# Self-attention with the values as the stationary operand, the mask on TensorE, and another order of steps

### What is the reference?

```python
xn = (x - mu) * jax.lax.rsqrt(var + LN_EPS) * ln_gamma + ln_beta
q, k, v = heads(xn @ Wq + bq), heads(xn @ Wk + bk), heads(xn @ Wv + bv)
q, k = apply_rope(q), apply_rope(k)
scores = einsum('bhid,bhjd->bhij', q, k) / sqrt(32)
scores = scores * mask + (1.0 - mask) * -1e9      # causal
probs = softmax(scores, axis=-1)
out = einsum('bhij,bhjd->bhid', probs, v)
x = _layernorm(x + (x + out @ Wo + bo))
```

### Which lines change?

- V in place of O: the values are stationary (for head j a block of 128 columns, zeros around its 32 columns, high and low parts in different column places), and the turned probabilities move, up to 256 columns at once. The output of a group is born turned, [128 columns of four heads, 256 rows], with the high and low contributions on different partitions in two halves of a bank; ScalarE copies one (low_o), VectorE adds.
- The row sums come from ScalarE's exponential (accum_out). VectorE takes eight reciprocals, copies each to 32 columns (rec), TensorE turns them (R), VectorE multiplies the output with them.
- The mask is added in PSUM by a bfloat16 matmul of an identity with the causal block, for each head; the maximum is a reduction over two heads, and the exponential reads PSUM itself.
- The input norm goes from VectorE to ScalarE. ScalarE and GpSimd split the output (ohi). "pot" and the division go.
- The steps have a new order; projections (nproj, nval, py) stand by themselves, no longer interleaved with value matmuls. py counts as two uses of the ring.

```diff
-PE1 = ([("S", 0), ("pO", 0), ("val", 1), ("pO", 1), ("nz", 0), ("nz", 1)] + turns_of(0) + [("pot", 0), ("pot", 1)]
-       + [("S", 1), ("nproj", 0), ("O", 0, 0), ("nproj", 1), ("O", 1, 0)] + turns_of(1) + [("py", 0)]
-       + [("S", 2), ("O", 0, 1), ("nproj", 2), ("O", 1, 1), ("nproj", 3)] + turns_of(2) + [("py", 1)]
-       + [("S", 3), ("O", 0, 2), ("nval", 0), ("O", 1, 2)] + [("nturn", i) for i in range(4)] + turns_of(3))
+PE1 = ([("S", 0), ("val", 1), ("nz", 0), ("nz", 1), ("pV", 3), ("pR", 3), ("nproj", 0), ("py", 0)] + turns_of(0)
+       + [("S", 1), ("py", 1), ("V", 0), ("R", 0), ("nproj", 1)] + turns_of(1)
+       + [("S", 2), ("nproj", 2), ("V", 1), ("R", 1), ("nproj", 3)] + turns_of(2)
+       + [("S", 3), ("nturn", 0), ("nturn", 1), ("V", 2), ("R", 2), ("nval", 0), ("nturn", 2), ("nturn", 3)] + turns_of(3))
...
+DVE1 = (parts_of(0, 0, 2) + [("val", 1), ("nz", 0), ("nz", 1), ("pV", 3), ("pR", 3), ("nproj", 0), ("nstat", 2), ("py", 0)] + turns_of(0)
+        + [("rec", 0)] + parts_of(1, 0, 2) + [("py", 1), ("V", 0), ("R", 0), ("pstat",), ("nproj", 1)] + turns_of(1)
+        + [("rec", 1)] + parts_of(2, 0, 2) + [("nproj", 2), ("V", 1), ("R", 1), ("pnorm",), ("nproj", 3)] + turns_of(2)
+        + [("rec", 2)] + parts_of(3, 0) + [("nturn", 0), ("nturn", 1)] + parts_of(3, 2) + [("V", 2), ("R", 2), ("nval", 0), ("nturn", 2), ("nturn", 3)]
+        + turns_of(3) + [("rec", 3)])
+ACT1 = (parts_of(0, 0, 1) + [("nz", 0), ("nz", 1)] + parts_of(0, 2) + [("pV", 3)] + parts_of(0, 3) + [("pohi", 3), ("split", 0), ("split", 1)] + turns_of(0)
+        + parts_of(1, 0, 1) + [("nnorm", 2)] + parts_of(1, 2) + [("V", 0)] + parts_of(1, 3) + [("ohi", 0)] + turns_of(1)
+        + parts_of(2, 0, 1, 2) + [("V", 1)] + parts_of(2, 3) + [("ohi", 1)] + turns_of(2)
+        + [("nturn", 0), ("nturn", 1)] + parts_of(3, 0) + [("V", 2)] + parts_of(3, 1, 2) + [("ohi", 2), ("nturn", 2)] + parts_of(3, 3)
+        + [("nturn", 3)] + turns_of(3))
...
-                pool.memset(fp(v[t][:, :, D1:WIDE]), 1.0)
+                pool.memset(fp(v[t][:, :, :]), 0.0)
...
                     if kind == "S":
-                        g = step[1]
-                        for j in range(4):
-                            act.wait_ge(s["max_ready"], 4 * (QUADS * b + g) + j + 1)
-                            for t in range(T):
-                                last = act.activation(probs[:, j, S_COL[t]], probs[:, j, S_COL[t]], ACT.Exp, scale=-1.0, bias=negmax[:, t, j:j + 1])
-                            last.then_inc(s["exp_done"], 1)
+                        g, j = step[1:]
+                        act.wait_ge(s["max_ready"], 2 * (QUADS * b + g) + j // 2 + 1)
+                        for t in range(T):
+                            last = act.activation(probs[:, j, S_COL[t]], S_ps[:, j, S_COL[t]], ACT.Exp, bias=negmax[:, t, j:j + 1],
+                                                  accum_out=sums[:, g % 2, t, j:j + 1])
+                        last.then_inc(s["exp_done"], 1)
...
+                    elif kind == "nnorm":
+                        act.wait_ge(s["rstd_ready"], b + 3 if step[1] == 2 else step[1] + 1)
+                        for t in range(T):
+                            last = act.activation(xs[:, t, :], xs[:, t, :], ACT.Identity, scale=rstd[:, 0, t:t + 1], bias=shift[:, 1, t:t + 1])
+                        last.then_inc(s["z_ready"], 1)
...
+                    elif kind in ("V", "pV"):
+                        ps = R_ps[ring.bank(step)]
                         act.wait_ge(s["r_ready"], ring.use(step))
+                        act.wait_ge(s["r_dve"], sum_before(b, ring, step))
+                        for i in range(2):
+                            last = act.activation(low_o[high_rows[i], :], ps[high_rows[1 - i], i * L:(i + 1) * L], ACT.Copy)
+                        last.then_inc(s["low_ready"], 1)
+                    elif kind in ("ohi", "pohi"):
+                        g = step[1]
+                        act.wait_ge(s["r_dve"], ring.freed(("pR" if kind == "pohi" else "R", g)))
+                        act.activation(oTh[:, g, :], o[g % 2][:, :], ACT.Copy).then_inc(s["o_hi"], 1)
...
                     if kind == "S":
-                        g = step[1]
-                        stand(dve, s["s_ready"], QUADS * b + g + 1, s["stood"])
-                        for j in range(4):
-                            for t in range(T):
-                                last = dve.tensor_tensor_reduce(probs[:, j, S_COL[t]], S_ps[:, j, S_COL[t]], mask[:, L - P * (t + 1):L], -1.0, -MASKED,
-                                                                ALU.add, ALU.min, negmax[:, t, j:j + 1])
-                            last.then_inc(s["max_ready"], 1)
+                        g, j = step[1:]
+                        dve.wait_ge(s["s_ready"], QUADS * b + g + 1)
+                        for t in range(T):
+                            last = dve.tensor_reduce(negmax[:, t, j:j + 2], S_ps[:, j:j + 2, S_COL[t]], AX.X, ALU.max, negate=True)
+                        last.then_inc(s["max_ready"], 1)
+                    elif kind == "rec":
                         g = step[1]
+                        dve.wait_ge(s["exp_done"], 4 * (QUADS * b + g) + 4)
+                        own_step(own, dve.reciprocal(rsum[:, :, :], sums[:, g % 2, :, :]))
+                        dve.tensor_copy(rec[:, g % 2, :, :, :], rsum[:, :, :].unsqueeze(3).to_broadcast([P, T, 4, D1])).then_inc(s["rec_ready"], 1)
...
+                        for i in range(2):
+                            h = high_rows[i]
+                            last = dve.tensor_tensor(o[g % 2][h, :], ps[h, i * L:(i + 1) * L], low_o[h, :], ALU.add)
+                        last.then_inc(s["r_dve"], 1)
+                    elif kind in ("R", "pR"):
+                        g = step[1]
+                        dve.wait_ge(s["r_ready"], ring.use(step))
+                        dve.wait_ge(s["r_dve"], ring.freed((kind.replace("R", "V"), g)))
+                        dve.tensor_tensor(o[g % 2][:, :], o[g % 2][:, :], ps[:, 0:L], ALU.mult).then_inc(s["r_dve"], 1)
...
+            def values(ps, step):
+
+                g = step[1]
+                for j in range(4):
+                    to = ps[:, j // 2 * L:(j // 2 + 1) * L]
+                    for a in range(T):
+                        blocks = slice(BLOCKS1.index((j, a, a)) if a else BLOCKS1.index((j, 0, 0)), BLOCKS1.index((j, T - 1, a)) + 1)
+                        for n, pT in enumerate((pTh, pTl)):
+                            last = pe.matmul(to[:, a * P:L], v[a][:, g, j * P:(j + 1) * P], pT[g % 2][:, blocks, :],
+                                             start=(j % 2, a, n) == (0, 0, 0), stop=(j % 2, a, n) == (1, T - 1, 1))
+                return last
...
-                            stand(pe, s["max_ready"], 4 * (QUADS * b + g), s["stood"])
+                            stand(pe, s["exp_done"], 4 * (QUADS * b + g), s["stood"])
...
+                        for j in range(4):
+                            last = pe.matmul(S_ps[:, j, P:3 * P], identb[:, :], causal[:, :].unsqueeze(1).to_broadcast([P, 2, P]),
+                                             start=False, stop=True)
```

More of the change, by code:

```diff
@@ L75 @@
 QUADS = HEADS // 4
[L76 to L84, removed]
+SPAN = P + D1
+BLOCKS1 = [(j, t, a) for j in range(4) for t in range(T) for a in range(t + 1)]
 UNITS1 = 3
@@ L100 @@
[L100 to L105, removed]
@@ L110 @@
+POOL1 = [("base",), ("pohi", 3), ("split", 0), ("split", 1), ("nproj", 0), ("nstat", 2), ("ohi", 0), ("pstat",), ("nproj", 1), ("nproj", 2),
+         ("ohi", 1), ("nproj", 3), ("ohi", 2)]
+RING1 = {"nz": 1, "nproj": 1, "nval": 1, "val": 1, "nturn": 1, "pV": 1, "V": 1, "pR": 1, "R": 1, "T": 1, "py": 2}
 RBANKS = 4
 FIRST_PE1 = ([("nz", 0), ("nz", 1)] + [("nproj", i) for i in range(4)] + [("nval", 0)] + [("nturn", i) for i in range(4)])
-FIRST_DVE1 = [("nstat", 0), ("nnorm", 0), ("nz", 0), ("nz", 1), ("nproj", 0), ("nproj", 1), ("nproj", 2), ("nproj", 3), ("nval", 0),
-              ("nstat", 1), ("nnorm", 1)] + [("nturn", i) for i in range(4)]
@@ L114 @@
-FIRST_ACT1 = [("nz", 0), ("nz", 1)] + [("nturn", i) for i in range(4)]
+FIRST_DVE1 = [("nstat", 0), ("nz", 0), ("nz", 1), ("nproj", 0), ("nproj", 1), ("nproj", 2), ("nproj", 3), ("nval", 0),
+              ("nstat", 1)] + [("nturn", i) for i in range(4)]
+FIRST_ACT1 = [("nnorm", 0), ("nz", 0), ("nz", 1), ("nnorm", 1)] + [("nturn", i) for i in range(4)]
 FIRST_POOL1 = [("nstat", 0)] + [("nproj", i) for i in range(4)] + [("nstat", 1)]
@@ L120, in without @@
     return [st for st in order if st[0][0] != letter and (st[0], letter) != ("base", "p")]
-FINISH_PE1 = [("pO", 0), ("pO", 1), ("pot", 0), ("pot", 1), ("py", 0), ("py", 1)]
+FINISH_PE1 = [("pV", 3), ("pR", 3), ("py", 0), ("py", 1)]
 FINISH_DVE1 = FINISH_PE1 + [("pstat",), ("pnorm",)]
-FINISH_ACT1 = [("pot", 0), ("pot", 1)]
-FINISH_POOL1 = [("pO", 0), ("pO", 1), ("base",), ("pstat",)]
+FINISH_ACT1 = [("pV", 3), ("pohi", 3)]
```

(139 more changed lines are left out.)

63 lines of the change are left out of this document (29 added, 34 removed).

### What does the profiler show before the change?

How to read it: one execution, slowest core, us unless ns; L and a number is a source line. 1 busy time by engine, 2 the same in 40 slices (tenths; PEclk the granted TensorE clock), 3 DMA queues, 4 the chain that set the end, 5 groups by cost and what they waited for, 6 DMA issues and landing times. The chain is left out here.

```text
span 3556.3 us, 71258 instructions
## 1 busy us (share of the span) xinstructions
PE 3401.6 (96%) x23735; PEld 3012.0 (85%) x23735; DVE 1824.4 (51%) x4570; ACT 1601.9 (45%) x3722; POOL 1239.1 (35%) x1743
## 2 busy tenths in 40 slices
PE   6999999998999999999999969999999999999997
PEld 5888888886888888888888759899998988988987
DVE  5777777775766566666666532422224343334331
ACT  2444444444666556665666532322224343334331
POOL 3555555552444444444444401121112122122111
PEclk8999999997999999999999979999999999999999
DMA  2000010003110100110001031411114431313321
GB/s 85 25 35 29 24 35 35 35 30 136 37 42 29 41 31 34 41 41 29 35 35 36 19 138 53 147 53 53 49 51 147 147 140 60 127 71 142 106 90 43
DMA packets 97810, 225.86 MB, mean 64 GB/s; under 512 B 7776, under 2 KB 8032, under 8 KB 97760
## 3 DMA queue, kind: packets, MB, share of 16 engines
q1 hardware_dynamic: 83936, 174.89, 13.8%
q0 software_dynamic: 13824, 50.34, 3.9%
HBM read 165.40 MB, written 59.80 MB: 63 GB/s over the span
## 5 line engine op out<-in xcount | busy, mean ns | idle before, releaser
L1567 ACT ACTIVATE e_hf<-e_H,e_b1cur 128x256 f32<-128x256 f32 x512 | 215.4, 473 | 901.4 <-PE e_H L50 900.9
L48 PE MATMUL e_H<-e_xh,e_w1h 128*128 128x256 f32 x2048 | 581.0, 284 | 26.1 <-DVE e_w1l L1624 13.1
L1630 DVE TENSOR_TENSOR e_hl<-e_hf,e_hh 128x512 fp32r<-128x512 f32 x256 | 165.6, 689 | 833.5 <-ACT e_hh L1573 833.5
L49 PE MATMUL e_H<-e_xl,e_w1h 128*128 128x256 f32 x2048 | 580.8, 284 | 0.0
L50 PE MATMUL e_H<-e_xh,e_w1l 128*128 128x256 f32 x2048 | 580.8, 284 | 0.0
L48 PEld LDWEIGHTS e_H<-e_xh,e_w1h 128*128 128x128 f32 x2048 | 394.0, 192 | 34.0 <-issue 16.0
L48 PE MATMUL e_Y<-e_w2h,e_hh 128*128 128x512 f32 x1024 | 400.2, 391 | 4.0 <-DVE e_hl L1630 3.5
L49 PE MATMUL e_Y<-e_w2l,e_hh 128*128 128x512 f32 x1024 | 399.9, 391 | 0.0
L50 PE MATMUL e_Y<-e_w2h,e_hl 128*128 128x512 f32 x1024 | 398.3, 389 | 0.0
L49 PEld LDWEIGHTS e_H<-e_xl,e_w1h 128*128 128x128 f32 x2048 | 394.0, 192 | 4.6
L50 PEld LDWEIGHTS e_H<-e_xh,e_w1l 128*128 128x128 f32 x2048 | 394.0, 192 | 0.0
(11 more groups left out here) (208 smaller groups left out, 8558.1 us busy)
## 6 DMA issues: line engine op xcount, KB each, us to landing
e_raw<-in_L_ffn_W_dram SPq DMA_DIRECT2D x64, 1024.0 KB, 7.3
e_xraw<-x2T SPq DMA_DIRECT2D x32, 512.0 KB, 3.2
e_acc<-x POOLq DMA_DIRECT2D x32, 512.0 KB, 4.2
x<-e_acc POOLq DMA_DIRECT2D x32, 512.0 KB, 3.1
out_dram<-e_res POOLq DMA_DIRECT2D x32, 512.0 KB, 3.2
a_xs<-in_x_dram SPq DMA_DIRECT2D x17, 512.0 KB, 3.2
x<-c_acc SPq DMA_DIRECT2D x17, 512.0 KB, 2.8
x2T<-c_outT SPq DMA_DIRECT2D x17, 512.0 KB, 2.9
```

The source lines that it names most:

```text
L48: pe.matmul(out, sh, mh, start=first, stop=False)
L49: pe.matmul(out, sh, ml, start=False, stop=False)
L1567: last = act.activation(hf[j][:, a, :], H_ps[2 * (c % 2) + j][:, a * L:(a + 1) * L], ACT.Gelu, bias=b1cur[:, FT * c + 2 * j + a:FT * c + 2 ...
L1630: dve.tensor_tensor(hl[c % 2][:, 2 * j:2 * j + 2, :], hf[j][:, :, :], fp(hh[c % 2][:, 2 * j:2 * j + 2, :]), ALU.subtract).then_inc(s["h_lo ...
```

### How long did it take before?

| | |
|---|---|
| time, median of 3 runs | 3559.29 us |
| profiled execution, time and span | 3558.03 us, 3556.3 us |
| TensorE busy | 3401.6 us (96%) |
| VectorE, ScalarE, GpSimd busy | 1824.4, 1601.9, 1239.1 us |
| mean granted TensorE clock | 0.984 of full speed |
| expert stage, 256-column matmuls (e_H) | 3 x 2048 |

### Faster or slower?

The edit hardly moved the run time (+0.3%).

The changed kernel takes 3572.19 us (median of 9 runs, 3567.72 to 3573.99), the kernel before 3559.98 us (9 runs, 3556.98 to 3564.31): ratio 1.003, 95% interval 1.0022 to 1.0038. It is slower by about 12 us. The profiled execution's span went from 3556.3 to 3568.8 us.

The account below looks back on a forecast made before the run. TensorE was taken to bound the self-attention stage (busy 618.8 of 640 us). From 3559 us: 22 less issue time, 14 less bank waits, 20 more new waits, 2 more clearing, giving 3545 us, range 3512 to 3572.

Parts of the forecast that it names:

- VectorE loses more than it gets: VectorE in self-attention: sheds more work than it gains, as the mask and the copy to probabilities go; no size given.
- new waits of 0.3 us a group, 20 us in all: Self-attention groups: a charge of 0.3 us of new wait a group, adding 20 us to the whole.
- ScalarE's chain as the risk: Self-attention exponentials about 1 us a group too late, costing 64 us, ending near 3587 us; chance of slower overall 0.22.
- issue time, 0.35 us a group less: TensorE's self-attention matmuls: wider values minus added mask matmuls net 0.35 us a group, about 22 us less over 64 groups.
- the last group's wait for banks goes, up to 14 us: Last group's probability transposes: about 0.9 us a batch waiting for turned projections' banks should go, up to 14 us.
- the larger clearing of the values: Start of the kernel: clearing the larger values buffer adds 2 us.

### Why was the prediction wrong?

Forecast were 3545 us in a range of 3512 to 3572; measured were 3572.19 us, ratio 1.003, the other way and just above the range. In the profiled executions the change cost 12.5 us where the sum had a gain of 14. Of these 26.5 us, 9.0 lie in the 14 inner batches, which gained 5.0 us where the sum had 14, and 19.7 at the edges of the stage (first scores, first and last batch), where the sum had no net cost; stages that the change does not touch take 2.2 off. Two terms failed, then: the new waits, and the edges.

**The main cause.** VectorE's order of steps is what turned a gain into a loss. For each group it takes eight reciprocals and spreads them by a copy before it takes the next group's row maxima, though TensorE turns the reciprocals only behind the values, two steps later. With these two moved behind the maxima for three groups of four, and nothing else changed, the kernel took 3534.17 us, ratio 0.9923 to the kernel before, against 1.003 with them ahead: 37 us of the span (3568.8 to 3531.8), of which 34.7 in the 14 inner batches. The way is a loop between two engines that work in order. Late maxima make late exponentials on ScalarE; behind those in its queue stands the copy of the output's low half; VectorE waits for that copy with the value sum, and the output norm and the bias of the last projection stand behind the sum; that bias frees the bank that TensorE needs for its next turns. So TensorE waited 0.86 us there and 0.47 us at the next values. In one batch read in order of time the bias came 2.59 us later than with the reciprocals late; 1.64 us of that stood at the value sum already, and 0.94 us is the norm, which took 2.50 us against 1.56, so a slower norm is part of the loop's price.

**The loop was tested at three links.** With the output norm moved out of it the kernel took 3546.44 us (0.9959), and both waits went. Without ScalarE's accumulator reads, which leaves the row sums out, it took 3548.91 us (0.9965), the wait for the bias went and the other stayed. With the reciprocals late both went, and a batch fell from 48.94 to 46.57 us.

**Step: "VectorE loses more than it gets".** This failed, and with it the sum had no term for VectorE's queue. VectorE is busy 470.2 of 640 us after, 471.2 before. Summed over its instructions it did lose (551 to 502 us between 150 and 780 us), but those of before overlapped each other more. The mask, the head sums and the input norm went, but a pair of maxima over two heads takes 0.68 + 0.41 us, the spreading copy 0.51 us on average, a value sum 2 x 0.42 us, and an instruction of the output norm went from 0.58 to 1.29 us. Nor is the busy share (73%) what counts: what stands ahead of the maxima in the queue does.

**Step: new waits of 0.3 us a group, 20 us in all.** The term was mis-sized. It comes to 1.2 us a batch; the loop alone cost 2.4, by the kernel with the reciprocals late. Named waits of TensorE grew from 1.4 to 3.0 us a batch where the sum let them go from 1.4 to 1.7 (0.9 gone, 1.2 new). They cost more than their idle time: where 0.86 and 0.47 us of idle are named, the fourth scores and the turns behind them take 2.36 + 1.72 us from start to start, against 1.34 + 0.79 with the reciprocals late, 1.95 us more.

**Step: ScalarE's chain as the risk (exponentials 1 us a group too late, 3587 us).** Half right. Removing its accumulator reads took the ratio from 1.003 to 0.9965, so they mattered; but inside the batches TensorE hardly waited for the exponentials themselves (2.3 us in 12 batches). The cost came back through VectorE.

**Step: issue time, 0.35 us a group less.** Right in direction, too small. Values went from 2.75 to 1.87 us a group (1.95 forecast, with all 16 priced at 256 columns where eight have 128), the mask costs 0.37 us (0.45 forecast), which alone is 0.5 us a group. Two transposes of reciprocals behind the values take 0.16 to 0.25 us, eight of the old output took 1.24 us a batch (1.47 less 0.23 of wait). The gain was there to be had: the kernel with the reciprocals late does an inner batch 2.8 us faster than the kernel before.

**Step: the last group's wait for banks goes, up to 14 us.** Half right. At the last probability transposes 0.18 of the 0.90 us stayed, on another cause. But the wait moved: the step of VectorE that had ended it now ends one of 0.89 us at the next batch's first scores, also in the kernel with the reciprocals late. That the sum's 14 us were won is not shown.

**The edges.** The sum had 2 us for the larger clearing of the values and took the first and last batch for batches like the others; they cost 19.7 us. The first scores come 4.7 us later: GpSimd clears the values for 4.40 us while the first input norm waits for its reciprocal root, and the norm itself takes 1.52 us on ScalarE where VectorE took 1.00. First and last batch have no neighbour's projections to put between the steps of the chain, so more of its delays are seen: TensorE's named waits are 6.5 us in the first batch (1.3 before) and 14.7 us in the last with its tail (3.9 before), and the two stretches are 6.4 and 8.7 us longer. The clock took part: granted were 0.92 in the first batch, 0.96 before, and from these shares and the lengths of the two an estimate is some 2 of its 6.4 us. With the clearing later and the last batch's projections together, 1.5 and 3.0 us came back, the latter with a wait of 3.38 us before an output projection, which went, and the kernel took 3563.38 us (1.0007). With the reciprocals late, 15.4 us of loss at the edges remain against the kernel before (4.8 + 4.0 + 6.5); how much of it belongs to the longer chain, to the input norm on ScalarE, to the clock, or to the order of those two batches was not tried.

### What carries over to other kernels?

When work moves between engines that each go through a list in order, follow the loop that closes across their queues (who waits for whom, and what stands ahead of that in its queue), not the busy shares: a step that nobody needs yet, ahead of one that starts a chain, can cost more than its own length where the loop closes. Here some 0.6 to 1.0 us ahead of the maxima cost 2.4 us a batch, of which 2.1 lay between the fourth scores and the next batch's first ones. Price the first and the last turn of a software pipeline by themselves, since there the chain has nothing to hide behind.

### What did the runs show of the hardware?

The same output norm on VectorE (two instructions, 128x512 each) takes 1.00 us when GpSimd is idle, in the tail of the changed kernel, and 2.50 us beside GpSimd's turn; the two rows (start, busy us):

```profile
444.67 2.50 DVE L549 TENSOR_SCALAR a_acc<-a_acc,a_mv,a_rstd 128x512 f32<-128x512 f32 x2
...
866.11 1.00 DVE L549 TENSOR_SCALAR a_acc<-a_acc,a_mv,a_rstd 128x512 f32<-128x512 f32 x2 [1.35 <-POOL a_rstd L407]
```

The spreading copy likewise takes 0.29 us in the last batch and 0.72 or 1.02 us beside GpSimd. In all traces one instruction of the norm takes 0.54 to 0.55 us where no GpSimd instruction overlaps it, and 0.53 to 1.65 us where one does; the copy 0.29 to 0.30 us against 0.29 to 1.04. So GpSimd beside it is not enough: the norm of 1.56 us with the reciprocals late also has GpSimd beside it almost throughout, and which of GpSimd's instructions slow it was not separated. The loop was longer where its steps met the wrong ones: the norm's mean is 1290 ns in the changed kernel and 821 ns with the reciprocals late, from 150 to 780 us. The Trainium skill, "SBUF — State Buffer", section "Who interferes with whom", says that VectorE and GpSimd share a pair of ports under an exclusive lock, and that copies and tensor_scalar can be among the instructions that need it. The slow rows agree with that; no run here took GpSimd's work away to test it.

An accumulator read shows 206 ns of busy time, but costs less, since it overlaps the next exponential (a read from 440.34 for 0.19 us, the next exponential from 440.44). Four exponentials with their reads take 1.60 us from start to start in the changed kernel, four without them 1.23 us in the kernel without running sums (medians), so a read costs about 0.09 us.
